# Zeros of the placed values written by VectorE instead of GpSimd, with four fillers less, in a two-layer attention and expert kernel

### Which function is being tuned?

```python
x = x + attention0(layernorm(x), ctx, ctx, tau, delta)   # scores * tau + delta, / sqrt(8), softmax over 77 keys
x = x + ffn0(layernorm(x))                               # top-1 of 8 low-rank additions, relu, 128 -> 512 -> 128
x = x + attention1(layernorm(x), ctx, ctx, tau, delta)
x = x + ffn1(layernorm(x))                               # top-1 of 8 experts, gelu, 128 -> 512 -> 128, times probability
```

### Which lines change?

VectorE writes the zeros of `VP[:, 0]`, right after the idle tile and before its first wait for x; GpSimd no longer does. A semaphore of its own, `values_zeroed`, stands for them. Layer 1's zeros stay with GpSimd. Three entries of `FILL` are smaller: 4 to 3 ahead of the first maximum, 5 to 3 ahead of the fourth, 5 to 4 ahead of the first transpose of maxima.

```diff
-FILL = {('q', 0, 0, 0): 6, ('max', 0, 0, 0): 4, ('max', 0, 0, 3): 5, ('max', 0, 0, 4): 1, ('max', 0, 0, 5): 1, ('max',
-        0, 0, 6): 1, ('mt', 0, 0, 0): 5, ('wo', 0, 1): 7, ('q', 1, 0, 0): 3, ('xt', 1, 1): 5, ('max', 1, 0, 2): 1,
+FILL = {('q', 0, 0, 0): 6, ('max', 0, 0, 0): 3, ('max', 0, 0, 3): 3, ('max', 0, 0, 4): 1, ('max', 0, 0, 5): 1, ('max',
+        0, 0, 6): 1, ('mt', 0, 0, 0): 4, ('wo', 0, 1): 7, ('q', 1, 0, 0): 3, ('xt', 1, 1): 5, ('max', 1, 0, 2): 1,
...
         zeroed = sem("zeroed")
+        values_zeroed = sem("values_zeroed")
...
             def place_values(l):
                 sp.wait_ge(v_ready, l + 1)
-                sp.wait_ge(zeroed, 6 + l)
+                if l == 0:
+                    sp.wait_ge(values_zeroed, 1)
+                else:
+                    sp.wait_ge(zeroed, 6)
...
             finish(pool.memset(MR[:, :, :, :, 0:2], 1.0), zeroed)
-            finish(pool.memset(VP[:, 0], 0.0), zeroed)
             pool.wait_ge(in_small, 16)
...
             def ones_columns(l):
                 m = vm.unsqueeze(3).to_broadcast([TW, NT, HALF, DK])
+                if l == 0:
+                    pool.wait_ge(values_zeroed, 1)
...
             dve.memset(idle[:, :], 1.0).then_inc(idle_ready, 1)
+            dve.memset(VP[:, 0], 0.0).then_inc(values_zeroed, 1)
             for s in orders["dve"]:
...
                         pe.wait_ge(v_placed[l][b], 16 * len(HEADS))
-                        pe.wait_ge(zeroed, 6 + l)
+                        pe.wait_ge(values_zeroed, 1)
+                        if l == 1:
+                            pe.wait_ge(zeroed, 6)
                         pe.wait_ge(ones_col, 2 * B * (l + 1))
```

### What does the profiler show before the change?

The page is one execution under the profiler, slowest core; times in us unless marked ns, Lnnn a source line. Parts: engine busy times, 40 slices in busy tenths (PEclk is TensorE's granted clock), DMA queues, the critical chain, the costliest instruction groups (busy, mean ns, idle before and its releaser), DMA issues.

```text
span 184.5 us, 3434 instructions
## 1 busy us (share of the span) xinstructions
PE 165.5 (90%) x906; PEld 115.3 (62%) x906; DVE 121.5 (66%) x355; ACT 98.8 (54%) x234; POOL 72.1 (39%) x95
## 2 busy tenths in 40 slices
PE   6866999999999996599999998899679999999980
PEld 2622666566655853446955654553568999999970
DVE  1897896689384298948395998653588772665420
ACT  5873184875646044006238944476266667776540
POOL 8899250000405027000011000035268677967872
PEclk9997899999999999879999999999999999999998
DMA  6500004400000000001799940002720139200000
GB/s 176 192 3 3 6 4 102 165 0 2 0 4 0 0 2 3 5 3 11 177 394 402 510 179 0 4 22 96 221 99 6 60 94 259 81 13 5 23 27 3
DMA packets 14483, 15.48 MB, mean 84 GB/s; under 512 B 6842, under 2 KB 11205, under 8 KB 14400
## 3 DMA queue, kind: packets, MB, share of 16 engines
q1 hardware_dynamic: 12944, 13.29, 22.6%
q0 software_dynamic: 1088, 1.60, 2.6%
q10 hardware_dynamic: 432, 0.37, 0.8%
HBM read 13.50 MB, written 5.44 MB: 103 GB/s over the span
## 4 chain that ended last, share of the span: by engine, by line
PE 65%; DVE 15%; issue 8%; POOL 4%; DMA 3%; ACT 2%; POOLq 1%; SPq 1%; DVEq 0%; ACTq 0%
PE acc L1013 15%; PE acc L1115 10%; PE scores L1103 9%; PE scores L998 5%; PE shared L1060 4%; PE shared L1046 4%; PE shared L973 4%; PE shared L907 3%; DMA X<-in_x 3%; DVE MR L768 2%; PE shared L955 2%; DVE QG L758 2%; PE shared L1020 2%; POOL slots L556 2%; DVE XN L729 2%
## 5 line engine op out<-in xcount | busy, mean ns | idle before, releaser
L1013 PE MATMUL acc<-P,VP 123*128 123x512 f32 (+1 forms) x80 | 39.8, 595 | 0.4 <-ACT P L641 0.4
L687 ACT ACTIVATE HT<-scores,B 128x128 f32<-128x128 f32 x88 | 25.2, 374 | 10.2 <-PE scores L1103 8.9
L768 DVE TENSOR_REDUCE MR<-shared 128x4 f32<-128x308 f32 x64 | 27.2, 471 | 4.8 <-PE shared L973 4.1
L641 ACT ACTIVATE P<-scores 123x512 f32<-123x512 f32 (+1 forms) x40 | 22.9, 596 | 13.8 <-PE scores L998 13.3
L547 POOL TENSOR_TENSOR X<-X,ROWS 128x512 f32<-128x512 f32 x6 | 7.6, 1271 | 57.9 <-DVE XN L729 57.9
L564 POOL DMA_INDIRECT out<-XS,token x22 | 22.1, 1005 | 7.9 <-issue 5.4
L973 PE MATMUL shared<-KG,QG 98*128 98x308 f32 x64 | 22.6, 419 | 1.9 <-DVE QG L758 1.7
L1115 PE MATMUL acc<-W,HT 128*128 x176 | 23.1, 278 | 1.0 <-ACT HT L687 1.0
L1103 PE MATMUL scores<-XST,HT 128*128 128x128 f32 x176 | 23.2, 276 | 0.0
L1115 PEld LDWEIGHTS acc<-W,HT 128*128 128x128 f32 x176 | 21.1, 192 | 1.6 <-issue 1.6
L998 PE MATMUL scores<-QG,KG 102*123 102x512 f32 (+1 forms) x48 | 21.4, 504 | 0.1
(11 more groups left out here) (122 smaller groups left out, 250.4 us busy)
## 6 DMA issues: line engine op xcount, KB each, us to landing
W<-in_w SPq DMA_DIRECT2D x16, 256.0 KB, 6.3
slots<-in_empty SPq DMA_DIRECT2D x1, 2860.0 KB, 13.9
XS<-slots SPq DMA_DIRECT2D x2, 650.0 KB, 6.2
XS<-slots SPq DMA_DIRECT2D x2, 390.0 KB, 3.8
W<-in_ffn0w SPq DMA_DIRECT2D x1, 534.0 KB, 5.7
XS<-slots SPq DMA_DIRECT2D x2, 260.0 KB, 2.9
X<-in_x SPq DMA_DIRECT2D x2, 256.0 KB, 4.4
B<-in_b SPq DMA_DIRECT2D x1, 512.0 KB, 5.2
```

The costliest lines, as they stand in the source:

```text
L641: act.activation(P[0:w, n % NP], scores[n % 2][0:w, :], ACT.Exp).then_inc(probs_ready, 1)
L687: ins = act.activation(HG1[:, t % NHB, c], hidden[t % 2][:, c], ACT.Gelu_apprx_tanh, bias=B1[:, bass.ds(expert[t] * NF + k, 1)])
L768: dve.tensor_reduce(MR[:, b, qt, g, 2:2 + HG], bank(s)[:, 0:GK].rearrange("p (h k) -> p h k", h=HG), AX.X, ALU.max).then_inc(max_read, 1)
L1013: pe.matmul(acc[half][:, :], VP[0:w, l, b, j, half], P[0:w, n % NP, :], start=(j == 0), stop=(j == NT - 1)).then_inc(probs_used, 1)
```

### How long did it take before?

| what | value |
|---|---|
| time before, median of 3 runs | 186.37 us (184.87 to 189.01) |
| the profiled execution's own time, and its span | 186.34 us, 184.5 us |
| TensorE, VectorE, ScalarE, GpSimd busy | 165.5, 121.5, 98.8, 72.1 us |
| TensorE's mean granted clock | 0.978 |
| GpSimd writes the zeros of VP, layer 0 | 2.82 to 5.05 us |
| GpSimd's first operation on the delta rows (tau8) | starts at 5.15 us |
| x of the second batch has landed | 7.64 us |
| VectorE's KG, then its four QG steps | 11.43 to 12.94, 12.97 to 16.05 us |
| 24 DMAs that place the values of layer 0, issued | 9.28 to 29.28 us |
| first product with VP | 25.96 us |

### What was expected?

In the first 22 us VectorE's order of work was taken to bound the kernel, with TensorE busy nearly all the time behind it. 1.05 + 0.4 + 0.1 = about 1.5 us; 186.37 - 1.5 = 184.9 us, range 183.2 to 187.0.

### What happened to the run time?

New time over old: 0.990, so faster.

| | before | after |
|---|---|---|
| median, 22 runs each | 186.45 us (184.76 to 189.02) | 185.35 us (182.60 to 188.04) |
| ratio | | 0.990, 95% interval 0.986 to 0.994 |
| profiled execution's own time, span | 186.34, 184.5 us | 185.08, 183.2 us |
| TensorE's mean granted clock in it | 0.978 | 0.967 |

The change saves 1.0% (0.6 to 1.4%), or about 1.9 us of 186.45; it is faster by less than 2%. The ratio leaves out, on both sides, the executions more than 1.5% above the fastest, so it is not the quotient of the two medians (0.994). The two profiled executions differ by 1.3 us.

A forecast was written before the change was run, and what follows sets the result against it.

The forecast's parts named there:

- Ks: Scaled-key steps on VectorE in the opening: lose 0.88 us of hold and 0.17 us of gap, 1.05 us on the path.
- The zeros fit: VectorE before the statistics: zeros cost about 2.4 us and should just fit into its 2.83 us of idle time.
- The way to a slower end: Opening: moved addition holds the XN steps by 0.9 us, TensorE at half clock into the scores, 2 us more: about 187.8 us.
- The fillers and the clock: TensorE, low clock: two fillers fewer before the fourth maximum save 0.9 us, some 0.5 returns; the transposes' one perhaps 0.1.
- The shift lasts to the end: Behind the opening: TensorE is busy nearly all the time, so the 1.5 us gain should last to the end.

### Why it came out so

**The main cause.** Moving the zeros to VectorE let GpSimd finish its addition for the delta rows before VectorE's Ks steps (the scaled keys), which took 2.11 us beside that addition and 0.98 without it. That moved the queries and maxima 0.97 us forward, and TensorE's idle time behind the third maximum with them (14.95 to 16.10 us before, 13.98 to 15.13 after). TensorE's granted clock, which had fallen to its lower level at the end of that idle time, then stayed at 1.00. Together, with the shorter fillers, that put the first scores (the first product of queries and keys that the softmax takes) 2.85 us sooner. Alone, the zeros with the old fillers put them 2.41 us sooner; the old kernel with only that idle time filled by four matmuls, 1.57 us sooner. In the profiled executions 1.5 us of the 2.85 went again beside a lower clock: 0.83 with 0.81 instead of 0.91 between 70 and 88 us, and 0.67 with 0.91 instead of 1.00 between 120 and 140 us.

**Ks: right.** The prediction had the Ks steps lose 0.88 us of hold and 0.17 of gap once the addition ended before them, 1.05 in all. They became 1.13 us shorter; x of the second batch landed 0.16 us later (7.80 us, before 7.64), and the path moved by 0.97 us. With a second, unused addition put beside Ks in the changed kernel, Ks took 2.13 us again, with a gap of 1.28 us on the chain, over when that addition had ended. The Trainium skill, page "SBUF — State Buffer", section "SBUF: two separate sides", says the same: VectorE and GpSimd share a port pair, a VectorE operation with two SBUF inputs contends for it only with a GpSimd operation that reads SBUF, and the loser blocks for the whole instruction. This case agrees on both halves: beside the addition the first Ks step took 1.41 us, beside GpSimd's memset, which reads nothing, 0.53.

**The zeros fit: right.** Estimated at 2.4 us, they took 2.19, and VectorE still waited 0.20 us for x.

**The way to a slower end did not come.** It had the moved addition hold the XN steps (the normalised x) as it had held Ks, by 0.9 us, and the clock stay low into the scores, for 2 us more. The XN steps took 1.15 us, less than before (1.38): the addition began at 7.46, when they had just ended, and the next statistics waited for x, which landed at 7.80. The low clock into the scores did come with the fillers cut and the zeros left on GpSimd (0.50 from 16.1 to 22 us), and put the scores 0.4 us later, not 2.

**The fillers and the clock: here the prediction failed.** It took the fall of the clock at 16 us as given, and so priced the two fillers fewer ahead of the fourth maximum at 0.46 us each, of which about half returns: 0.4 us, and 0.1 for the one fewer ahead of the transposes. The fall was not given, and the term was mis-sized because the clock's return was no part of it: the stretch from the maxima to the scores brought 1.9 us (2.85 - 0.97) instead of 0.5. And the cut is not what brought it: with the fillers alone cut, the clock still fell, stayed low until 22 us, and the scores came 0.4 us later; on top of the moved zeros, at full clock, the cut is worth 0.31 us (5.04 instead of 5.35 us from the fillers ahead of the fourth maximum to the scores).

**The shift lasts to the end: also wrong.** TensorE is indeed busy nearly all the time behind the opening, but its rate is not fixed. In eight profiles the stretch between the second products of the two batches, in the first feed-forward part, took 27.1 us at a granted clock of 1.00 between 70 and 88 us, 28.5 at 0.91, 29.4 to 30.1 at 0.81 and 30.9 at 0.72. The old kernel with the idle time behind the third maximum filled by four matmuls is behind the change by 1.28 us at the first scores, and was ahead of it by 1.6 us at the end of its profile, in which the clock never fell so (mean 0.996). Its ratio to the kernel before is 0.9865 (0.9818 to 0.9912) and that of the change 0.990 (0.986 to 0.994); the intervals overlap, so which of the two is the faster over many executions is not shown.

**The total.** Forecast 184.9 us, 1.5 us gained; measured 185.35 us, and by the ratio 1.9 us gained. That the total came so near is luck. Two errors point opposite ways: the sum had 1.55 us early where the profile has 2.85, and it took nothing off later where the profile lost 1.5.

**What stays open.** Why the clock falls in one idle time of 1.15 us and not in another. It fell in the one from 14.95 to 16.10 us in three profiles: the kernel before, the one with only the fillers cut, and the one with eight fillers instead of four ahead of the first maximum. By the granted clocks of stretches of 0.2 us, the fall came at about 16.0, 15.4 and 15.6 us. It did not fall in the idle times from 14.68 to 15.83 us (the change with the second addition), from 14.11 to 15.26 (the zeros moved, the fillers kept) and from 13.98 to 15.13 (the change). The position is a difference that these rows show; that it is the reason is not shown. Filling the wait ahead of the first maximum, from 1.47 down to 0.61 us, did not help. The Trainium skill, page "TensorE: Matmul & The Clock Gate", section "What's actually happening", has the moment at which the clock changes vary with the gate's phase at the kernel's start. The three moments here differ by 0.6 us, though TensorE's work ahead of them differed only in fillers; no run here shows the phase itself.

Open too is how the change brings later falls; that it has more of them, the mean granted clocks of all executions suggest. The 22 of the change average 0.966 and the 62 of the kernel before, run beside the experiments, 0.965. Yet in the profile of before the early fall alone takes 0.009 off the mean (an estimate: 0.50 lost for 2.4 us, 0.14 for 3.5 us and 0.03 for 1.1 us, over 184.5 us), and the change's profile does not have that fall. If these profiles are typical in that, the change's later stretches ran lower on average than those before. With the idle time behind the third maximum filled in both, the old kernel averages 0.987 (10 executions, three of them at 0.996 or 0.997) and the changed one 0.969 (12 executions, none above 0.988). Filling the waits near 70 to 76 us was not tried.

### What carries over to other kernels?

When a VectorE step on the path is longer than its twins, look at what GpSimd does beside it: moving an operation that reads SBUF by 1.7 us gave 1 us without touching the step. Read the granted clock of the stretch before pricing anything on TensorE, and ask what its idle time just before is made of; four matmuls nobody reads, in the right 1.15 us, took 1.35% off the old kernel (0.9 to 1.8%), where the rearrangement took 1.0% (0.6 to 1.4%), and together they took no more than that. Fillers behind that idle time cost 0.31 us once the clock was full. A lead won in the opening does not reach the end whole as long as later stretches have two speeds: compare the clock of the same late stretch in both kernels, and the mean clock over many executions, before a gain is added up.

### What did the runs show of the hardware?

- The idle time that decides can be short: with four matmuls of 0.26 us in an idle time of 1.15 us the granted clock of the next 2.4 us was 1.00 instead of 0.50.
- Behind a fall, fewer filling matmuls went with a longer low stretch: 0.50 from 18.5 to 22 us with three and four of them, 0.86 with five and five, in one profile each.
- A VectorE step with two inputs in SBUF took 1.41 us beside a GpSimd addition and 0.53 beside a GpSimd memset.
- VectorE wrote 2,560 f32 zeros in 2.19 us, 0.86 ns an element, and 512 bf16 ones in 0.48 us, 0.94 ns; GpSimd wrote the same 2,560 in 2.23 us.
